# One convolution strip in flight where three were

## What was changed

The constant `X_OUT` goes from 3 to 1. The wait in front of strip d is then for the landing of strip d-1, where it was for that of strip d-3. It holds for strips 1 to 7; strips 8 to 15 have no such wait, before or after.

```diff
-X_OUT = 3
+X_OUT = 1
```

## What the kernel has to compute

```python
x = x + L0_ffn(einsum('bct,bcd->bdt', x, weights[condition]))   # 6-bit weights
# second block, conditioning: a convolution over time per channel
K = 2.0 * einsum('hn,hnl->hl', Cs, exp(P)).real                 # kernel, 1024 steps
u_m = x * (arange(1024) < length[:, None])
y = irfft(rfft(u_m, 2048) * rfft(K, 2048))[..., :1024] + u_m * D
y = y * mask
# second block, linear layer: weights from 4-bit or 8-bit tables, by the row's norm
x = x + where(norm(y) > 64, y @ w_high.T, y @ w_low.T) + bias
```

## Baseline

| | before |
|---|---|
| time, median of 3 runs | 263.72 us (263.12 to 264.21) |
| profiled execution, span of the slowest core (7) | 259.9 us |
| spans of cores 0 to 7 | 255.8, 258.6, 253.6, 259.1, 251.7, 257.5, 254.2, 259.9 us |
| TensorE (PE) busy | 224.7 us, 86% |
| VectorE / ScalarE / GpSimd busy | 166.4 / 95.2 / 45.3 us |
| chain that ended last | PE 56%, DVE 18%, DMA 11%, issue 5% |
| strips, 14 issues of 512 KB | 7.7 us to landing, median |
| lookup products L743, idle before, nothing seen | 7.1 us on PE |

### Its profile

The page is one execution under the profiler, slowest core; times in us unless marked ns, Lnnn a source line. Parts: engine busy times, 40 slices in busy tenths (PEclk is TensorE's granted clock), DMA queues, the critical chain, the costliest instruction groups (busy, mean ns, idle before and its releaser), DMA issues.

```text
span 259.9 us, 9339 instructions; the slowest of 8 cores (251.7 to 259.9 us)
## 1 busy us (share of the span) xinstructions
PE 224.7 (86%) x4138; PEld 185.3 (71%) x4138; DVE 166.4 (64%) x380; ACT 95.2 (37%) x219; POOL 45.3 (17%) x63
## 2 busy tenths in 40 slices
PE   3648479689996897964959999999999999999995
PEld 3644475587994897964858575658568888888884
DVE  3873985959999999872835984474765694232202
ACT  3625256396445572632103118070247301012000
POOL 1005600032221402110000001600005920007000
PEclk9999777899999999985668999999999999999999
DMA  7999999987632320329989453280200001001011
GB/s 174 301 301 339 285 274 326 316 289 204 164 64 82 92 55 5 67 38 198 135 245 229 173 126 124 59 289 9 63 3 3 3 3 43 3 0 43 0 40 42
DMA packets 19016, 33.83 MB, mean 130 GB/s; under 512 B 1920, under 2 KB 14480, under 8 KB 18848
## 3 DMA queue, kind: packets, MB, share of 16 engines
q1 hardware_dynamic: 12160, 24.49, 32.2%
q10 hardware_dynamic: 6816, 8.75, 13.6%
HBM read 31.06 MB, written 2.17 MB: 128 GB/s over the span
## 4 chain that ended last, share of the span: by engine, by line
PE 56%; DVE 18%; DMA 11%; DVEq 7%; issue 5%; SPq 1%; ACT 1%; POOL 0%; ACTq 0%; POOLq 0%
PE ps L743 18%; PE ps L900 17%; PE ps L865 12%; DMA xin<-in_x 6%; PE ps L830 5%; DVE ps L996 5%; DMA lo_direct<-in_lo 4%; DVE onehot L978 3%; DVEq L995 2%; PE ps L876 2%; DVE x1t L1223 1%; DVE y_sb L1261 1%; PE ps L776 1%; DVE lo_direct L960 1%; DVE front L938 1%
## 5 line engine op out<-in xcount | busy, mean ns | idle before, releaser
L743 PEld LDWEIGHTS ps<-bd,onehot 128*128 128x128 fp8e4 x3072 | 82.7, 98 | 25.8 <-issue 18.0
L743 PE MATMUL ps<-bd,onehot 128*128 128x36 bf16 x3072 | 86.0, 181 | 16.9 <-issue 7.1
L996 DVE COPY_PREDICATED ps<-hi_words,ps 128x384 f32<-128x384 uint8 (+1 forms) x132 | 50.7, 387 | 37.1 <-PE ps L743 29.7
L579 ACT ACTIVATE w<-ps 128x96 f32<-128x96 f32 (+1 forms) x88 | 16.9, 244 | 113.8 <-DVE ps L996 113.5
L900 PE MATMUL ps<-xc,w_hi 128*128 128x512 f32 (+1 forms) x144 | 42.6, 373 | 0.0
L830 PE MATMUL ps<-ht,q_t 128*128 128x256 f32 x256 | 38.0, 308 | 3.0 <-issue 1.6
L830 PEld LDWEIGHTS ps<-ht,q_t 128*128 128x128 f32 x256 | 35.3, 212 | 4.4 <-ACT q_t L546 1.8
L865 PE MATMUL ps<-strips,x1m 128*32 128x512 f32 (+3 forms) x336 | 32.4, 487 | 0.0
L447 POOL TENSOR_TENSOR w_lo<-w,w_hi 128x1024 fp32r<-128x1024 f32 x8 | 19.2, 2431 | 72.9 <-ACT w_hi L605 72.9
L900 PEld LDWEIGHTS ps<-xc,w_hi 128*128 128x128 f32 x144 | 26.1, 189 | 4.4 <-issue 0.2
L900 PE MATMUL ps<-xc,w_lo 128*128 128x512 f32 (+1 forms) x72 | 26.3, 366 | 0.0
(11 more groups left out here) (127 smaller groups left out, 198.6 us busy)
## 6 DMA issues: line engine op xcount, KB each, us to landing
strips<-kpad SPq DMA_DIRECT2D x14, 512.0 KB, 7.7
xin<-in_x SPq DMA_DIRECT2D x8, 512.0 KB, 16.3
w<-in_x SPq DMA_DIRECT2D x8, 512.0 KB, 10.2
q_raw<-in_q SPq DMA_DIRECT2D x4, 768.0 KB, 14.7
lo_direct<-in_lo ACTq DMA_DIRECT2D x2, 960.0 KB, 12.1
lo_words<-in_lo_top ACTq DMA_DIRECT2D x8, 192.0 KB, 4.8
lo_words<-four_dram ACTq DMA_DIRECT2D x8, 192.0 KB, 5.2
hi_words<-in_hi ACTq DMA_DIRECT2D x10, 144.0 KB, 4.8
```

The source lines that it names most:

```text
L579: last = a.activation(w1[:, l, t:t + 2, s], view[:, :, :, leaf], ACT.Copy)
L743: last = mm(ps[:, 4 + 2 * u + i, k * GO * LW:(k + 1) * GO * LW], onehot[c % 2][:, k, t + i, :], bd[c % 2][:, part, k, :], start=(part == 0 ...
L996: last = v.copy_predicated(view[:, :, :, 0:w], masks[:, l].unsqueeze(3).to_broadcast([P, 2, k, w]), view[:, :, :, w:2 * w])
```

## Timing with the edit

Slower: a run takes 1.7% more time than it did.

| | before | after |
|---|---|---|
| time, median | 263.42 us (263.04 to 264.21, 4 runs) | 269.43 us (266.69 to 279.19, 4 runs) |
| ratio after/before | | 1.0174, interval 1.0101 to 1.0248 |
| profiled execution, slowest core | 259.9 us (core 7) | 267.1 us (core 0) |
| mean of the eight cores' spans, profiled | 256.3 us | 260.4 us |
| PE busy, slowest core | 224.7 us | 224.7 us |

The change costs 1.7%.

What follows compares the result with a forecast made beforehand. TensorE was taken to bound the kernel from the convolution on. Core 3, 3.6 us later, would end 2.8 us over the slowest of before; with a few tenths for clock, 3.3 us in all: 267.0 us, range 263.2 to 270.5.

Steps and rivals of the forecast that it cites:

- TensorE's two stops of 3.5 us: Where the eight strips are read: stops of 3.57 and 3.54 us on core 7, expected to shrink or vanish.
- A chain of 41 us: Eight strips one after another: 5.5 us for each of the first four, 4.8 for the rest, 41 us in all.
- the 4.5 called the least: Time of a strip issued first into a quiet queue, 4.5 us; eight in a row make 36 us, the least possible.
- a wait for strips four to seven: Before the second group: stops removed return as this wait, so all eight cores start near or after their present time.
- A few tenths: Addition of a few tenths of a us where the wait lowers TensorE's clock.
- The predicted 3.3 us: Whole predicted loss: core 3 ending 2.8 us over the slowest of before, plus a few tenths for the clock.
- Core 3 would be the slowest, 2.8 us over: Core 3's chain, 117.53 to 158.7 us, delays its second group 3.6 us; it ends near 262.7.
- The other side: Rival: lone strips land in 4.5 us, chain 36 us, slowest core gains some 1.4 us, 262.3; no separate chance given.

## Looking back

### Why the prediction held, and where its sum was off

**The cause, outright.** The kernel is slower, 1.7% by the ratio, because the strips lost their overlap: with one under way each waits for the landing of the one before. Eight issues took 34.7 us in the mean of the cores where they took 18.0, because a strip alone takes about 5 us and some 3.5 of those do not depend on its bytes (halving them took off 0.74 us). TensorE then waited for strips 2.9 us in front of the first group and 2.6 us in front of the second, in the mean, and up to 5.5 and 5.9 us. On the slowest core the wait of 5.9 us was paid a second time in clock. A side effect of the change is that four later strips, 8 to 11, are issued together; with these spread out and the chain kept the kernel was still 1.5% slower, and with these issued together and three strips under way it was not slower (0.996).

**TensorE's two stops of 3.5 us were taken for code held up by strip packets.** Right. With no strip moving in that stretch these stops shrank from 4.2 us a core to 0.04, and in each of the 17 stops of 0.8 us or more before, a packet of TensorE's code ended 1.3 to 1.6 us ahead of its next product. With one strip under way, 1.6 us of all such stops were left of 5.4 up to the second group, so the change does bring 3.8 us a core there. This is the gain that is given back.

**A chain of 41 us, from four strips at 5.5 and four at 4.8 us.** The total was close, its terms less so: 39.7 us in the mean, 40.6 on core 7 (117.6 to 158.2), 45.3 on core 0. The first two took 6.6 and 7.2 us on core 0, beside ScalarE's loads, its eighth 7.4 us beside the later strips; and 14 of the 64 strips took 3.6 to 4.0, under the 4.5 called the least.

**The stops are given back as a wait for strips four to seven.** The wait came, largest on the two slowest cores (5.9 and 4.7 us); 0.2 to 3.2 on the rest. But the giving back had happened before it. The prediction put the wait in front of the first group at nothing; it was 2.9 us in the mean, and that group began at 136.6 us where it began at 136.9, without the stops. With only strips 1 to 3 one at a time this wait stood alone, longer than here, and the kernel lost 0.7%. Freed of the wait for strips four to seven, with all transfers in place, the kernel took 264.0 and 265.0 us beside 261.1 for before, still about 1.3% more, with stops of up to 3.2 us inside the second group in the wait's place.

**"A few tenths" for the clock.** This term of the sum failed in size. The 32 products behind the wait took 5.90 us for 3.43, 2.5 us; from the second group to the end that core needed 106.0 us where the slowest of before needed 103.6. Low clock was there in the first group too, which the sum did not have: its first 32 products took 5.17 us in the mean for 3.50. The predicted 3.3 us became 4.6 by the ratio (0.0174 of 263.4).

**Core 3 would be the slowest, 2.8 us over.** It was not: its strips began at 114.6 us, not 117.5, its second group 2.7 us earlier than before instead of 3.6 later, and it ended at 257.7. Where a core's chain begins varied by 5 us in both kernels, and which core is slowest changed from run to run. That the sum, made for this one core, came within 2.4 us of the measured median (267.0 against 269.43) is in part luck.

**The other side, a chain of 36 us.** Four cores, 3 to 6, came near it with 37.3 to 37.7 us; the other four took 40.6 to 45.3. Core 6's chain ran from 113.1 us to 150.4, and that core ended at 254.1 us, 254.2 before. Core 4's was as short but began at 117.0, and it ended at 260.0 us, 251.7 before. The slowest cores had neither an early start nor this pace.

The slowest cores, step by step: the second group begins at 161.1 us where it began at 156.3 (4.8 us later), and the rest takes 2.4 us more, together the 7.2 us between the two profiled spans. In the mean of the cores it is 4.1 us: the second group begins 3.2 us later, where 1.7 us of slow products in the first group and the wait of 2.6 us are more than enough, and the rest takes 0.9 us more.

What stays open is how the loss divides between the two waits, the clock and further stops. With only strips 4 to 7 one at a time (1.3% slower), three cores stopped for 5 to 6.6 us just in front of the second group; with two strips under way (0.6% slower), seven cores stopped there for 2.4 to 5.0 us. These too are late code: in each of these ten stops a packet of it ended 1.3 to 1.6 us ahead of TensorE's next product. What held it up at that place is not shown, as no run took the traffic away there.

### What to carry to other kernels

Before limiting transfers to one under way, multiply the time of a lone one by their number and lay that beside the time to the first use; here 8 times 5 us stood against the 37 us between the first issue and the second group, and even a limit of two cost 0.6% against one of three. When a wait of several us appears in front of TensorE, price the products behind it at half clock as well; here that came behind most such waits, though not behind all. Look for such a wait in front of every group that reads what is delayed, not only the last. A stop for nothing seen that falls every 128 products was late code here: lay the packets of the instruction queue beside it, look for the large transfers, and take their traffic away in one run to prove it.

### What the runs showed of the hardware that was not expected

- A 512 KB strip issued when no other was under way, in rows of 4 KB, landed in 3.6 to 7.4 us over the eight cores; half of it in 3.0 to 6.9. This spread is larger than the effect of its size, 0.74 us in the mean.
- TensorE's code is itself traffic on the DMA engines, 16 KB per 128 products, 0.8% of their time; held up by strips it cost 5.4 us a core, and up to 7.1. Before, TensorE went on 1.3 to 1.6 us after such a packet had ended.
- Stops for code did not shrink in step with the number under way: 5.4 us with three, 5.6 with two, 1.6 with one, and 6.4 where only the last four were alone. With one under way TensorE also waited for strips, and late code can be hidden in such a wait. That the stops depend on what moves when the code is due fits this, but is not shown by itself.
